# Two rings of four chunks in place of three in a graph convolution: the low part is written over the raw chunk

### What does this kernel compute?

```python
def _graph_conv(feats, adj, W, b):
    agg = adj @ feats
    cat = jnp.concatenate([feats, agg], axis=-1)
    return jax.nn.relu(jnp.einsum('nd,df->nf', cat, W) + b)
h = _graph_conv(x, adj, W1, b1)
out = jax.nn.relu(_graph_conv(h, adj, W2, b2) + h)
return layernorm(x + out)          # eps 1e-5, no scale, no shift
```

### What does the change do?

`raw` and `chunk_lo` of the same slot now lie at the same addresses: `raw` is allocated in a scope of its own, which is closed at once, and `chunk_lo` is allocated in the freed place. VectorE's subtraction reads `raw` and writes `chunk_lo` in place. The load of chunk n waits until TensorE has used chunk n-4, in place of waiting until its low part is made. All buffers allocated behind move down by four chunks.

```diff
@@ -82,8 +82,10 @@
-        raw = [sb(f"raw{i}", [P, CK, BLOCK]) for i in range(RING)]
         chunk_hi = [sb(f"chunk_hi{i}", [P, CK, BLOCK], F32R) for i in range(RING)]
+
+        with ExitStack() as loaded:
+            raw = [sb(f"raw{i}", [P, CK, BLOCK], F32, loaded) for i in range(RING)]
         chunk_lo = [sb(f"chunk_lo{i}", [P, CK, BLOCK], F32R) for i in range(RING)]
@@ -212,7 +214,8 @@
             def load_chunk(src, c, n):
                 if not isinstance(n, int) or n >= RING:
-                    sp.wait_ge(lo_ready, n - RING + 1)
+
+                    sp.wait_ge(chunk_used, n - RING + 1)
                 sp.dma_start(raw[c % RING][:], src).then_inc(raw_landed[c % RING], 16)
```

### What does the profiler show before the change?

How to read it: one execution, slowest core, us unless ns; L and a number is a source line. 1 busy time by engine, 2 the same in 40 slices (tenths; PEclk the granted TensorE clock), 3 DMA queues, 4 the chain that set the end, 5 groups by cost and what they waited for, 6 DMA issues and landing times.

```text
span 796.3 us, 10284 instructions
## 1 busy us (share of the span) xinstructions
PE 789.6 (99%) x3505; PEld 654.5 (82%) x3505; DVE 433.9 (54%) x505; ACT 343.3 (43%) x365; POOL 15.4 (2%) x14
## 2 busy tenths in 40 slices
PE   9999999999999999999999999999999999999997
PEld 7888888888888888888888888888888888888886
DVE  6854545445455355454444556655565565556563
ACT  6744443444434344444344444344343434334341
POOL 0000000000000000000000000000000000000000
PEclk9999999999999999999999999999999999999999
DMA  9965746648567475574666748686786869677671
GB/s 333 395 229 158 248 173 177 228 153 241 178 164 239 161 213 178 171 231 179 189 221 213 237 146 275 217 273 234 222 269 178 271 220 279 233 215 265 185 256 35
DMA packets 114978, 172.83 MB, mean 217 GB/s; under 512 B 71056, under 2 KB 72720, under 8 KB 114960
## 3 DMA queue, kind: packets, MB, share of 16 engines
q1 hardware_dynamic: 114384, 172.07, 67.4%
q10 hardware_dynamic: 576, 0.52, 0.2%
HBM read 156.31 MB, written 8.39 MB: 207 GB/s over the span
## 4 chain that ended last, share of the span: by engine, by line
PE 99%; DVE 0%; issue 0%; POOLq 0%; POOL 0%; ACT 0%
PE acc L752 30%; PE acc L753 30%; PE acc L754 30%; PE lin L754 2%; PE lin L752 2%; PE lin L753 2%; PE z_t L754 1%; PE z_t L752 1%; PE z_t L753 1%; PE back L767 0%; PE acc L772 0%; POOLq L61 0%; DVE stats L594 0%; POOL rstd L744 0%; ACT norm L414 0%
## 5 line engine op out<-in xcount | busy, mean ns | idle before, releaser
L494 DVE TENSOR_TENSOR chunk_lo<-raw,chunk_hi 128x1024 fp32r<-128x1024 f32 (+1 forms) x260 | 312.7, 1207 | 300.9 <-ACT chunk_hi L343 299.5
L343 ACT ACTIVATE chunk_hi<-raw 128x1024 fp32r<-128x1024 f32 x252 | 267.4, 1061 | 414.3 <-PE acc L754 377.1
L752 PE MATMUL acc<-chunk_hi,z_hi 128*128 128x512 f32 (+1 forms) x520 | 200.7, 386 | 0.0
L754 PE MATMUL acc<-chunk_hi,z_lo 128*128 128x512 f32 (+1 forms) x520 | 200.6, 386 | 0.0
L753 PE MATMUL acc<-chunk_lo,z_hi 128*128 128x512 f32 (+1 forms) x520 | 200.6, 386 | 0.0
L752 PE MATMUL acc<-chunk_hi,x_hi 128*128 128x512 f32 x508 | 197.8, 389 | 0.0
L754 PE MATMUL acc<-chunk_hi,x_lo 128*128 128x512 f32 x508 | 197.6, 389 | 0.0
L753 PE MATMUL acc<-chunk_lo,x_hi 128*128 128x512 f32 x508 | 197.6, 389 | 0.0
L752 PEld LDWEIGHTS acc<-chunk_hi,z_hi 128*128 128x128 f32 x520 | 97.7, 188 | 19.8
L754 PEld LDWEIGHTS acc<-chunk_hi,z_lo 128*128 128x128 f32 x520 | 97.7, 188 | 19.7
L753 PEld LDWEIGHTS acc<-chunk_lo,z_hi 128*128 128x128 f32 x520 | 97.7, 188 | 19.6
(11 more groups left out here) (82 smaller groups left out, 367.6 us busy)
## 6 DMA issues: line engine op xcount, KB each, us to landing
raw<-adj_t SPq DMA_DIRECT2D x252, 512.0 KB, 3.9
row_in<-squares SPq DMA_DIRECT2D x240, 32.0 KB, 2.8
feat_raw<-x_t SPq DMA_DIRECT2D x8, 512.0 KB, 5.8
h_t<-act_t SPq DMA_DIRECT2D x8, 512.0 KB, 3.7
feat_raw<-h_t SPq DMA_DIRECT2D x8, 512.0 KB, 4.3
res_h<-h_t SPq DMA_DIRECT2D x8, 512.0 KB, 4.7
res_x<-x_t SPq DMA_DIRECT2D x8, 512.0 KB, 5.7
out<-norm SPq DMA_DIRECT2D x14, 256.0 KB, 4.1
```

Source lines behind the costliest of these rows:

```text
L343: nc.scalar.activation(chunk_hi[c % RING][:], raw[c % RING][:], ACT.Copy).then_inc(hi_ready, 1)
L494: return nc.vector.tensor_tensor(out=out_lo, in0=src, in1=hi.bitcast(F32), op=ALU.subtract)
L752: nc.tensor.matmul(dst, sh, mh, start=start, stop=False, skip_group_check=resumed)
L754: return nc.tensor.matmul(dst, sl, mh, start=False, stop=stop, skip_group_check=resumed)
```

### What were the times without the change?

| | us |
|---|---|
| time, median of 3 (lowest, highest) | 798.55 (797.93, 798.78) |
| time of the profiled execution | 798.07 |
| its span | 796.3 |
| TensorE matmul busy | 789.6 (99%) |
| VectorE busy | 433.9 (54%) |
| ScalarE busy | 343.3 (43%) |

### Did it help?

Run time went up by 8.9%.

The changed kernel takes 869.86 us (median of 6, 867.78 to 871.22) against 797.96 us (median of 6, 797.77 to 798.78): a ratio of 1.0893, 95% interval 1.0881 to 1.0904. It is slower by 72 us. The forecast was 829 us with a range up to 846.

A forecast was written before the change was run, and what follows sets the result against it. The prediction took TensorE to bound the kernel, at 99% of the chain. Stalls at block ends (10 and 13 us), first block (5), middle of layer 1's blocks (5) and change of layer (1) sum to 34 us, less 4: 829 us, range 812 to 846.

The forecast's parts named there:

- block ends: Chunk 0 behind each block: freeing acc is queued behind a held-back chunk; 10 us in layer 1, 13 us in layer 0.
- first block: First block, where the slices already show 395 GB/s: 5 us of stalls, by estimate.
- middle of layer 1's blocks: Middle of layer 1's blocks: moves and residuals lengthen the loads, 5 us by estimate.
- change of layer: At the change of layer: 1 us of stall, by estimate.
- TensorE is the limit: Whole kernel before: TensorE makes 99% of the chain and is busy at full clock throughout.
- ordinary chunks stay hidden: Ordinary chunks: 3.9 us transfer plus 2.3 us splits, 6.2 us, fits into 8.2; loads over about 5.8 us do not.
- Later loads collide less: Loads generally: those that start later collide less, so 4 us were taken off the sum of 34 us.

### Why the prediction went the right way and fell 41 us short

The forecast was 829 us, from a sum of block ends 23 us, first block 5, middle of layer 1's blocks 5, change of layer 1, less 4. The measured time was 869.9 us against 798.0, 72 us slower.

**The main cause.** The load of a chunk now starts only when TensorE releases its slot. The delay until SyncE issues it, its transfer and both splits (ScalarE's copy to the high part, VectorE's low part) must fit into the three chunks, 8.2 us, that TensorE works on meanwhile. Where they don't, TensorE waits: its waits of over 0.3 us past the usual start of the next matmul came to 0.8 us before and 49.2 us now, and half clock and slow restarts behind them cost most of the rest. With the three rings and the old addresses kept and only this wait changed, the kernel took 868.3 us against 869.9 for the full change. Sharing the place costs nothing that these runs resolve: the subtraction takes 1,208 ns in place and 1,207 ns apart.

**TensorE is the limit, and ordinary chunks stay hidden: right.** The median load lands in 4.1 us, 6.4 us with the splits, and at most chunks TensorE doesn't wait.

**The block ends, 10 us in layer 1 and 13 us in layer 0: right.** TensorE's waits at chunk 0, where it needs `acc` emptied, were 9.5 and 11.2 us. The mechanism is the order of work: VectorE and ScalarE empty `acc` only behind a chunk that has itself been held back. With `acc` emptied one chunk sooner and nothing else edited these waits were gone and the time fell by 19.1 us, to 850.7.

**The middle of layer 1's blocks, 5 us: mis-sized, and the largest miss in the waits.** It measured 16.8 us of TensorE's waits in blocks 1 to 7, all at chunk 10 (blocks and chunks are counted from 0). The forecast took the lengthened transfers as a small surplus over the limit. It didn't follow SyncE as a queue. Ahead of chunk 10 SyncE issues three times four 32 KB moves of 0.64 us each and the two 512 KB residual loads besides the chunk loads, 3.0 to 4.3 us from one chunk load to the next against 2.72 us for a chunk on TensorE, and ends 2.9 us late in the mean. The load then takes 5.1 us behind 1 MB of residuals and the moves. It took 5.0 us in the kernel before as well, and 5.1 + 2.3 us would still fit into 8.2: the term that failed is the issue delay, which the forecast put at nothing. In the kernel before the same queue slipped by the same 2.8 us, but from a lead: it was 6.5 us ahead of the release at chunk 7 and 3.7 us ahead at chunk 10. Neither part alone removes the wait. With half of the moves issued by ScalarE the delay fell to 0.7 us but the landing rose to 7.1, 860.0 us in all; with an eighth of the residual bytes loaded (the rest left out) the landing fell to 4.1 us but the delay was 3.5, 860.8 us; with both, the sum of the two fell from 8.0 to 5.1 us, the wait to nothing and the time to 843.2 us, 26.6 us less where the forecast had 5 to lose. With `acc` emptied sooner as well it was 821.0 us.

The run with half of the moves issued by ScalarE bears on a rule of the Trainium skill ("DMA: Bandwidth & Descriptors", Issuing engines are not separate DMA queues): DMAs end up on the same 16 engines whoever starts them, and a second issuer saves only the sequencer's time. The trace agrees: 2.3 us of delay were saved and 2.0 us came back as landing time. The same section calls the sequencer's time "usually small relative to the DMA itself". One move fits that, 0.6 us of issue against 3.0 us to landing, but four of them fill 2.55 us of every 2.72, and there the issue decides.

**The clock: missing from the sum.** The kernel before ran at full clock up to its last 2 us, and the forecast left it there. In the changed one the granted clock falls to half (1.2 GHz, matmuls 0.43 us apart in place of 0.23) in six stretches ahead of the end, each beginning in a wait of TensorE of 2.3 to 4.6 us or within 1.3 us behind it: one at a block end in layer 0, the others at chunk 10. That is 10.9 us in the profiled execution (11.3 us of excess against 0.4). In the other five the mean granted clock was 0.988 to 0.990 and not 0.984, which makes the clock's part there an estimated 7 to 9 us (0.010 to 0.012 of 868 us, less 0.002 of 796 us in the kernel before). The waits at chunk 10 of blocks 3, 5 and 6, 1.9 to 2.25 us, were followed by no half clock in this trace. The Trainium skill ("TensorE: Matmul & The Clock Gate", Part 1: The HAM clock gate) says that the array's default is the throttled state and that activity releases it. The trace agrees: the clock falls in or behind waits of TensorE and is back at full once it has worked on. The same part puts the ramp at under 1% of a typical kernel's span; here it is 1.3% of 865.8 us, since it is paid again at long waits.

**Restarts and small waits: missing too.** Behind a wait, short ones too, the second matmul starts about 0.34 us after the first; these and waits too short for the sum above are 7.7 us in all. TensorE also waits 3.4 us at chunks 13 to 15 of layer 0, whose loads stand among the moves for `z`. It is the same step of the forecast that failed there: in block 3 of layer 0 SyncE issued these loads 1.2 to 2.3 us behind the release, and ahead of it by 6.8 us and more in the kernel before.

**First block, 5 us: too much,** 1.1 us measured; **change of layer, 1 us: too little,** SyncE waits 4.5 us for `h` to land before it issues the next load, and TensorE waits 4.6 us at chunk 10 of layer 1's first block for it. **"Later loads collide less", for which 4 us were taken off: right in the first block alone.** There the first twelve loads behind the start landed in 4.4 us in the mean in place of 7.1, and that block cost little. Beyond them the mean landing rose from 4.0 to 4.1 us.

In sum: the forecast had 30 us, all of it waits, and they are 48; the clock and the restarts, 19 us in the profiled execution, had no term.

### What carries over to other kernels?

Before a prefetch is tied to the consumer's release, take for each chunk the time from release to use and subtract the whole path: the queue of the issuing engine at that point, the landing time at its local load, and each engine in between with the work queued ahead of it. The median chunk says little; the sum is decided at the few chunks where other issues and transfers crowd, and there a queue that served well from a lead may be slower than the consumer. Where a change makes TensorE wait for microseconds at a time, look for the clock in short stretches behind each wait, since coarse slices hide it.

### What did the runs show of the hardware?

Issuing a 32 KB move of 128-byte pieces takes SyncE 0.6 us; a 512 KB chunk load takes 0.33 us in the median, and up to 0.60 right behind such moves. Cutting a residual load from 512 KB to 64 KB made its issue longer, 0.60 to 0.65 us in place of 0.38 to 0.44, so the bytes don't set what the issue costs. That the shape of the access does is likely but not shown.

Waits of one length ended with and without a fall of the clock: 2.42 us with one in the changed kernel, 2.40 us without in the run where ScalarE issued half of the moves. What decides between them is left open here.
